# Rotary attention inside a state-space block: four heads of keys in one projection step, their layout made by DMA

### What is the reference?

```python
h = shift_token(x)
q, k, v = jnp.split(h @ wqkv, 3, axis=-1)
q, k, v = (to_heads(q), to_heads(k), to_heads(v))      # 8 heads of 64
q = l2norm(q) * qs
k = l2norm(k) * ksc
# rotary_xpos, rotate_half(x) = concat([-x2, x1]) of the two halves of a head
q = q * cos * scale + rotate_half(q) * sin * scale
k = k * cos / scale + rotate_half(k) * sin / scale
o = local_attention(q, k, v)      # softmax over this window and the one before
x = x + o @ wo
```

### What was edited?

A key step now takes four heads. The weights' columns are ordered so that its first projection gives the first halves of four heads and its second the second halves; no twin of the key weights is made. VectorE multiplies both banks once by the cosine table and once by the sine table (written in exchanged order), GpSimd adds over two banks, and the result goes to DRAM and back into the layout by pairs of heads that the scores want. A chunk has 2 key steps and then 4 query steps, 12 steps a layer. Key squares are now of both banks at once, and the sums of squares of keys and queries are taken once a chunk, after its last step. The query columns are ordered by members of the two halves, and the twin's columns are neighbours exchanged. The key tables have 4 parts instead of 2, so the tables of a layer grow by half. To make room, the rows of C for the scan are kept in two pieces that alternate, some buffers share space, and the load of layer 1's weights is issued when the scan block's output is there instead of after its layer norm. The places of values, norms and feed-forward pieces among the steps move with the step count.

```diff
-BLOCKS = 2 * PAIRS
-SQUARES = 2 * PAIRS
+QUADS = PAIRS // 2
+BLOCKS = QUADS + PAIRS
+SQUARES = 2 * NC2 * QUADS + PAIRS
...
-VALUES_AT = {8: (0, 1), 9: (2,), 10: (3,), 11: (4,)}
-ACT_NORM_AT = 8
+VALUES_AT = {6: (0, 1), 7: (2, 3), 8: (4,)}
+ACT_NORM_AT = 6
...
-PREPARE_AT = range(11, 17)
+PREPARE_AT = range(7, 13)
...
-            sp.wait_ge(s["batch_ok"], NC2)
+            sp.wait_ge(s["x1_ok"], NC2)
             for dst, src in layer_loads(1):
...
+            def rotated_out(l, ch, Q):
+                width = CCOLS[ch][1] - CCOLS[ch][0]
+                sp.wait_ge(s["raw_ok"], STEPS * l + BLOCKS * ch + Q + 3)
+                sp.dma_start(rotated[l, ch, Q, :, 0:width].rearrange("(p a) n -> p a n", a=2),
+                             rot[:, Q, :, 0:width]).then_inc(rot_out[ch][Q], 16)
+            def rotated_in(l, ch, Q):
+                c0, c1 = CCOLS[ch]
+                sp.wait_ge(rot_out[ch][Q], 16 * (l + 1))
+                sp.dma_start(kT[:, 2 * Q:2 * Q + 2, c0:c1],
+                             rotated[l, ch, Q].rearrange("(a r) n -> r a n", a=2)[:, :, 0:c1 - c0]).then_inc(k_in[ch][Q], 16)
             for l in range(LAYERS):
+                for ch in range(NC2):
+                    for Q in range(QUADS):
+                        rotated_out(l, ch, Q)
+                    for Q in range(QUADS):
+                        rotated_in(l, ch, Q)
...
-                col = (j // PAIRS) * INNER + (j % PAIRS) * P
+                col = 2 * j * P if j < QUADS else INNER + (j - QUADS) * P
...
-                pe.matmul(ps[:, bank + 1, 0:c1 - c0], w_rot[l][:, col:col + P], hs[:, c0:c1],
-                          start=True, stop=True).then_inc(s["qk_ps"], 1)
+                other = w_qkv[l][:, col + P:col + 2 * P] if j < QUADS else w_rot[l][:, col - INNER:col - INNER + P]
+                pe.matmul(ps[:, bank + 1, 0:c1 - c0], other, hs[:, c0:c1], start=True, stop=True).then_inc(s["qk_ps"], 1)
...
+            def norms(l, ch):
+                pe.wait_ge(s["sq_ok"], STEPS * l + (ch + 1) * BLOCKS + 2)
                 width = CCOLS[ch][1] - CCOLS[ch][0]
...
+                for k in range(2):
+                    for Q in range(QUADS):
+                        pe.matmul(ps[Q * GRP:(Q + 1) * GRP, 4 + ch, 0:width], heads[:, 0, :],
+                                  qsq[:, k_squares(ch, Q) + k, 0:width], start=(k == 0), stop=(k == 1),
+                                  skip_group_check=True)
+                    for Q in range(QUADS):
+                        rows = slice((QUADS + Q) * GRP, (QUADS + Q + 1) * GRP)
+                        mm = pe.matmul(ps[rows, 4 + ch, 0:width], heads[:, 1 + k, :], qsq[:, 2 * Q + k, 0:width],
+                                       start=(k == 0), stop=(k == 1), skip_group_check=True)
...
-                dve.tensor_tensor(qrot[:, st % 2, :, 0:c1 - c0], ps[:, 2 * (st % 2):2 * (st % 2) + 2, 0:c1 - c0],
-                                  tables[l][:, t:t + 2, c0:c1], ALU.mult).then_inc(s["halves_ok"], 1)
+                both = ps[:, 2 * (st % 2):2 * (st % 2) + 2, 0:c1 - c0]
+                if j < QUADS:
+                    dve.tensor_tensor(parts[:, st % 2, 0, :, 0:c1 - c0], both, k_tables_s[l][:, 0, :, c0:c1], ALU.mult)
+                    dve.tensor_tensor(parts[:, st % 2, 1, ::-1, 0:c1 - c0], both, k_tables_s[l][:, 1, :, c0:c1],
+                                      ALU.mult).then_inc(s["halves_ok"], 1)
+                else:
+                    dve.tensor_tensor(parts[:, st % 2, 0, :, 0:c1 - c0], both, q_tables_s[l][:, :, c0:c1], ALU.mult)\
+                        .then_inc(s["halves_ok"], 1)
...
-                dve.wait_ge(s["raw_ok"], STEPS * l + ch * BLOCKS + PAIRS + hp + 3)
+                dve.wait_ge(k_in[ch][hp // 2], 16 * (l + 1))
...
+                if j < QUADS:
+                    if ch:
+                        pool.wait_ge(rot_out[0][j], 16 * (l + 1))
+                    elif l:
+                        pool.wait_ge(rot_out[1][j], 16 * l)
+                    pool.tensor_tensor(rot[:, j, :, 0:c1 - c0], parts[:, st % 2, 0, :, 0:c1 - c0],
+                                       parts[:, st % 2, 1, :, 0:c1 - c0], ALU.add).then_inc(s["raw_ok"], 1)
```

More of the change, by code:

```diff
@@ L76 @@
 ATILES = AW // P
-BLOCKS = 2 * PAIRS
-SQUARES = 2 * PAIRS
+QUADS = PAIRS // 2
+BLOCKS = QUADS + PAIRS
+SQUARES = 2 * NC2 * QUADS + PAIRS
+ROTS = 2
 STEPS = NC2 * BLOCKS
@@ L138 @@
                [("wo", 1, 0), ("ag", 0, 0), ("ag", 0, 1), ("dev", 1, 0), ("var", 1, 0), ("ag", 0, 2), ("w2", 0, 0)]]
-FFN_IN_PROJ = {0: [("norm", 1, 0)], 1: [("ag", 1, 0)], 3: [("ag", 1, 1)], 4: [("ag", 1, 2)], 6: [("w2", 1, 0)]}
-VALUES_AT = {8: (0, 1), 9: (2,), 10: (3,), 11: (4,)}
-ACT_NORM_AT = 8
[L144 to L147, removed]
+FFN_IN_PROJ = {0: [("norm", 1, 0)], 1: [("ag", 1, 0)], 2: [("ag", 1, 1)], 3: [("ag", 1, 2)], 5: [("w2", 1, 0)]}
+VALUES_AT = {6: (0, 1), 7: (2, 3), 8: (4,)}
+ACT_NORM_AT = 6
+DVE_NORM_AT = {7: (0, 1), 8: (2, 3)}
+QUERY_NORMS_AT = 9
+INV_AT = {9: (0, 1), 10: (2, 3)}
+SCALED_AT = {10: (0, 1), 11: (2, 3)}
 SUM_AHEAD = min(FFN_IN_ATTN)
 LATE_INV_AT = {1: range(0, 4)}
-PREPARE_AT = range(11, 17)
+PREPARE_AT = range(7, 13)
 WO_BANKS = (5, 4)
@@ L171, in adaln_block @@
     c_rows = nc.dram_tensor("c_rows", (NS, UPRIGHT), F32, kind="Internal").ap()
+    rotated = nc.dram_tensor("rotated", (LAYERS, NC2, QUADS, 2 * P, CW), F32, kind="Internal").ap()
     with ExitStack() as ctx:
@@ L207, in adaln_block @@
         epsv = sb("epsv", [P, 5])
-        heads = sb("heads", [P, 2, GRP])
-        unhead = sb("unhead", [P, P])
+        heads = sb("heads", [P, 3, GRP])
+        unhead = sb("unhead", [P, 2, P])
         mask = sb("mask", [P, 2, BANK], BF16)
-        ARENA = 35700
+        ARENA = 34940
         arena = sb("arena", [P, ARENA])
@@ L275, in layer_weights @@
         def layer_weights(take):
-            return {"qkv": take(3 * INNER), "rot": take(2 * INNER), "o": take(PAIRS * D), "1": take(2 * HID),
-                    "2": take(FB * D), "tables": take(4 * AW)}
+            return {"qkv": take(3 * INNER), "rot": take(INNER), "o": take(PAIRS * D), "1": take(2 * HID),
+                    "2": take(FB * D), "tables": take(6 * AW)}
         used[0] = 0
-        first_weights = sb("first_weights", [P, 3 * INNER + 2 * INNER + PAIRS * D + 2 * HID + FB * D + 4 * AW])
+        first_weights = sb("first_weights", [P, 4 * INNER + PAIRS * D + 2 * HID + FB * D + 6 * AW])
         taken = [0]
@@ L290, in adaln_block @@
         w_2 = [w["2"].rearrange("p (a n) -> p a n", a=FB) for w in weights]
-        tables = [w["tables"].rearrange("p (a n) -> p a n", a=4) for w in weights]
+        k_tables_s = [w["tables"][:, 0:4 * AW].rearrange("p (t a n) -> p t a n", t=2, a=2) for w in weights]
+        q_tables_s = [w["tables"][:, 4 * AW:].rearrange("p (a n) -> p a n", a=2) for w in weights]
         hs = carve(AW)
@@ L300, in adaln_block @@
         vtok = carve3(NWIN, INNER)
[L301 to L305, removed]
+        parts_all = carve(8 * CW)
+        parts = parts_all.rearrange("p (s t a n) -> p s t a n", s=2, t=2, a=2)
+        qcos, qsin = parts[:, :, 0, 0, :], parts[:, :, 0, 1, :]
+        oT = parts_all[:, 0:PAIRS * OWN].rearrange("p (a n) -> p a n", a=PAIRS)
+        rot = carve(ROTS * 2 * CW).rearrange("p (s a n) -> p s a n", s=ROTS, a=2)
+        squares_all = carve(max(SQUARES * CW, 6 * BANK))
+        qsq = squares_all[:, 0:SQUARES * CW].rearrange("p (a n) -> p a n", a=SQUARES)
+        ex, pT, pr = (squares_all[:, 2 * BANK * k:2 * BANK * (k + 1)].rearrange("p (a n) -> p a n", a=2)
+                      for k in range(3))
         nlog = carve(CW)
@@ L329, in adaln_block @@
         c_in = [sem(f"c_in{k}") for k in range(C_PIECES)]
+        rot_out = [[sem(f"rot_out{ch}{Q}") for Q in range(QUADS)] for ch in range(NC2)]
+        k_in = [[sem(f"k_in{ch}{Q}") for Q in range(QUADS)] for ch in range(NC2)]
         mod_loads = [(wmod_s, wmod), (ident[:], k_ident)]
@@ L342, in layer_loads @@
             full = (FB - 1) * P
-            return [(w_qkv[l], wqkv[l]), (tables[l], k_tables),
+            return [(w_qkv[l], wqkv[l]), (weights[l]["tables"], k_tables),
                     (w_o[l], wo[l].rearrange("(a p) n -> p a n", p=P)), (w_1[l], w1[l]),
@@ L349, in adaln_block, with k_squares, members, twin_copy @@
         weights_in, weights_ok = [s["w0_in"], s["w1_in"]], [s["w0_ok"], s["w1_ok"]]
-        def head_halves(w):
-            return w[:, 0:2 * INNER].rearrange("p (h a d) -> p h a d", a=2, d=DH // 2)
+        def k_squares(ch, Q):
+            return PAIRS + 2 * (QUADS * ch + Q)
+        def members(w):
+            return w.rearrange("p (x a) -> p x a", a=2)
+        def twin_copy(l, a):
+            return members(w_rot[l])[:, :, a], members(w_qkv[l][:, INNER:2 * INNER])[:, :, 1 - a]
+        def scaled_table(l, t):
+            return k_tables_s[l][:, :, t, :] if t < 2 else q_tables_s[l][:, t - 2:t - 1, :]
         def table(act, name):
@@ L383, in c_load @@
```

(81 more changed lines are left out.)

17 lines of the change are left out of this document (8 added, 9 removed).

### What does the profiler show before the change?

The page is one execution under the profiler, slowest core; times in us unless marked ns, Lnnn a source line. Parts: engine busy times, 40 slices in busy tenths (PEclk is TensorE's granted clock), DMA queues, the critical chain, the costliest instruction groups (busy, mean ns, idle before and its releaser), DMA issues. The chain is left out here.

```text
span 504.4 us, 7091 instructions; the slowest of 8 cores (498.7 to 504.4 us)
## 1 busy us (share of the span) xinstructions
PE 409.2 (81%) x2120; PEld 255.5 (51%) x2128; DVE 418.7 (83%) x823; ACT 347.9 (69%) x598; POOL 340.3 (67%) x204
## 2 busy tenths in 40 slices
PE   8998367777777777777777777788997998997986
PEld 5645344444444444444444444456556876556864
DVE  1748999999999999999999999945677956577953
ACT  2149378888888888888888888952565842535831
POOL 2140399999999999999999999942552414342410
PEclk9799659999999999999999999997997999997999
DMA  7701663433643535435336433002430000030000
GB/s 205 207 1 30 181 160 127 141 125 124 148 124 121 151 127 135 136 126 148 124 125 147 127 125 125 2 0 68 163 84 1 2 1 1 1 85 0 1 1 23
DMA packets 17032, 46.96 MB, mean 93 GB/s; under 512 B 2402, under 2 KB 5140, under 8 KB 16740
## 3 DMA queue, kind: packets, MB, share of 16 engines
q1 hardware_dynamic: 16532, 46.11, 31.6%
q0 software_dynamic: 176, 0.33, 0.4%
q10 hardware_dynamic: 288, 0.08, 0.1%
HBM read 44.11 MB, written 0.57 MB: 89 GB/s over the span
## 5 line engine op out<-in xcount | busy, mean ns | idle before, releaser
L1450 POOL TENSOR_TENSOR arena<-arena 128x1712 f32<-128x1712 f32 x63 | 242.9, 3856 | 0.0
L1188 DVE TENSOR_TENSOR_SCAN arena<-ps,arena 128x580 f32<-128x580 f32 x128 | 181.1, 1415 | 0.1
L871 ACT ACTIVATE ps<-arena 128x1024 f32<-128x1024 f32 x128 | 143.3, 1119 | 36.5 <-DVE arena L1188 31.8
L569 PE MATMUL ps<-ident,arena 128*128 128x128 f32 x512 | 83.7, 287 | 64.7 <-DVE arena L1188 48.6
L576 PE MATMUL ps<-arena,ident 128*128 128x512 f32 x256 | 132.8, 601 | 0.5 <-ACT arena L881 0.5
L569 PEld LDWEIGHTS ps<-ident,arena 128*128 128x128 f32 x512 | 55.2, 143 | 128.2 <-DVE arena L1188 101.2
L881 ACT ACTIVATE arena<-ps,arena 128x256 f32<-128x256 f32 x256 | 105.0, 460 | 2.1 <-PE ps L569 2.0
L1179 DVE SCALAR_TENSOR_TENSOR arena<-ps,arena 128x444 f32<-128x444 f32 x128 | 75.9, 593 | 0.3
L1508 POOL TENSOR_TENSOR arena<-arena 128x512 f32<-128x512 f32 x18 | 18.8, 1042 | 38.8 <-DVE arena L1314 38.8
L1170 DVE TENSOR_TENSOR arena<-ps,arena 128x168 f32<-128x168 f32 x128 | 41.5, 326 | 1.1 <-PE ps L583 1.0
L583 PEld LDWEIGHTS ps<-arena,ident 128*128 128x128 f32 x128 | 24.6, 192 | 31.2 <-issue 30.8
(11 more groups left out here) (197 smaller groups left out, 570.5 us busy)
## 6 DMA issues: line engine op xcount, KB each, us to landing
arena<-b_rows SPq DMA_DIRECT2D x64, 512.0 KB, 3.9
arena<-c_rows SPq DMA_DIRECT2D x8, 272.0 KB, 6.2
arena<-arena SPq DMA_DIRECT2D x4, 512.0 KB, 5.6
first_weights<-in_k_tables SPq DMA_DIRECT2D x1, 1280.0 KB
arena<-in_k_tables SPq DMA_DIRECT2D x1, 1280.0 KB
first_weights<-in_ffn_wqkv SPq DMA_DIRECT2D x1, 768.0 KB
arena<-in_ffn_wqkv SPq DMA_DIRECT2D x1, 768.0 KB
xT<-in_x SPq DMA_DIRECT2D x2, 256.0 KB, 4.0
```

Of the source, the lines that this page charges most:

```text
L569: mm = pe.transpose(bank[:, b * DI + m * P:b * DI + (m + 1) * P], hst[G % STATES][:, m, tokens], ident[:])
L871: act.activation(decay(m), steps[:, m, :], ACT.Exp, scale=A[:, m, G:G + 1]).then_inc(s["da_ok"], 1)
L1188: dve.tensor_tensor_scan(hst[G % STATES][:, m, :], decay(m)[:, WARM:], dBu[G % 3][:, m, WARM:], start[:, G % 2, m:m + 1], ALU.mult, ALU.ad ...
L1450: pool.tensor_tensor(dBu[G % 3][:, :, EARLY:], du[:, :, EARLY:], row, ALU.mult).then_inc(s["dbp_ok"], 1)
```

### How long did it take before?

| | |
|---|---|
| Time, median of 2 runs | 505.48 us (504.62 to 506.33) |
| Profiled execution | 506.23 us, slowest core's span 504.4 us |
| Spans of the 8 cores | 498.7 to 504.4 us |
| TensorE busy | 409.2 us (81%) |
| VectorE busy | 418.7 us (83%) |
| ScalarE busy | 347.9 us (69%) |
| GpSimd busy | 340.3 us (67%) |

### Did it help?

New time over old: 1.0164, so slower.

The changed kernel takes 513.43 us (median of 11 runs, 511.89 to 514.74), the kernel before 504.80 us (median of 10, 503.42 to 507.60). The ratio is 1.0164, with a 95% interval of 1.0142 to 1.0186: slower by 1.6%, 8.6 us.

The account below looks back on a forecast made before the run. The prediction took TensorE to bound the changed stage, with the new key steps bound elsewhere. Some 4.5 us gained a layer, less 0.7 for sums of squares, left about 3.8, 7.5 in all: 498.0 us, range 493.5 to 502.5.

Parts of the forecast that it names:

- within 2%: Whole kernel: a time within 2% of the kernel before, given a chance of 0.70.
- TensorE bounds the stage, so a saved step is worth its TensorE time: Projections: TensorE sets the pace; four of sixteen steps saved at 1.45 us, up to 5.8 us a layer.
- 3.8 us a layer for the saved steps: Each layer: gain of some 4.5 us, with 0.7 us for sums of squares back on the path, leaves about 3.8.
- VectorE's table multiplications per chunk stayed the same work: Key steps: two multiplications of 0.82 us for four heads, where two steps had one each.
- Gain of a chunk, put at 2.2 us by the shorter series of steps: Each chunk: two key steps replace four of 1.45 us, gaining about 2.2 us instead of 2.9.
- Layer 1's first chunk was treated like the others: Layer 1's projection: the same gain of about 2.2 us a chunk was applied, with no separate term.
- The lengths of the key step's parts: Key step of four heads: VectorE needs 1.65 us in two multiplications of 0.82, GpSimd an estimated 1.6 to 1.9.
- The sums of squares at the end of a chunk: Behind each chunk's last step: sums of squares put 0.7 us a layer back on the path.
- The trip of the keys through DRAM hides: Projections: keys come first in a chunk and are scaled several steps later, so their trip should hide.
- a queue in DMA or on ScalarE: Keys queue behind layer 1's weights, or tables hold ScalarE; GpSimd waits, 5 us a layer lost, ending near 508 us.
- ScalarE's larger table work costs nothing: Tables of each layer: the larger tables run beside other work.
- slower by over 2%: Whole kernel: slower than the kernel before by over 2%, given a chance of 0.05.

### Why was the prediction wrong?

The forecast was 498.0 us, 7.5 us faster, with a range of 493.5 to 502.5; the kernel took 513.4 us against 504.8, 8.6 us slower. The forecast did give 0.70 to "within 2%", where 1.6% slower falls, but it looked for the change on the other side.

**Main cause: the clock of TensorE, which no term of the forecast held.** The first inverse of the key norms (a matmul that spreads them over the channels) now stands behind four projection steps of the second chunk instead of five. TensorE comes to it earlier in the chunk, VectorE finishes the norms later, and TensorE waits 1.5 us, on every core and in both layers; the kernel before had no such wait. Behind it the granted clock falls from 1.00 to 0.50 for about 10 us, on six of eight cores in layer 0 and on all in layer 1, and from the second chunk's first projection to the first scores it takes 23.0 and 23.2 us instead of 18.2 and 18.5. With two useless matmuls put into the wait the clock held, these stretches took 18.6 and 18.7 us, and the kernel 507.97 us instead of 513.4 (1.0043 of the kernel before instead of 1.0164). With the inverses issued one step later, behind five projection steps again, so that a projection stands in the place of the wait, they took 17.6 us and the kernel 506.29 us, the time of the kernel before (ratio 1.0006, 0.9982 to 1.0031). In the reverse direction, the kernel before took 522.0 us when its norms were worked out two steps later: a wait of 3.6 us in the same place, the clock at 0.50 behind it, 8.2 us a layer. The wait does not bring the fall each time: with the keys' trip through DRAM left out, the same 1.5 us wait was followed by 1.00 on six of eight cores in layer 0 and on two in layer 1. The two cores where the clock held behind it in both layers had spans of 501.4 and 502.2 us, the others 504.2 to 511.3 us. The Trainium skill says, on its page "TensorE: Matmul & The Clock Gate", under "What's actually happening", that "the default state is throttled, and activity releases the throttle"; the traces agree in kind, with pairs of projections at 1.44 and 1.27 us behind the wait and at 0.81 and 0.70 on a core whose clock held.

**Step that failed: TensorE bounds the stage, so a saved step is worth its TensorE time.** The forecast took 3.8 us a layer for the saved steps and put the cost of any new TensorE wait, and of the clock behind it, at nothing. In 358 to 368 us of the kernel before TensorE was indeed busy 10.00 of 10 us and VectorE only 5.83. But VectorE's share was uneven: in 364 to 368 and 368 to 372 us, where the norms are worked out, it was already busy 3.84 and 3.74 of 4.00 us beside TensorE's 4.00, so there was little to gain there before VectorE became the limit. In 364 to 368 us of the changed kernel VectorE is busy 3.97 of 4.00 us and TensorE 3.42. VectorE's table multiplications per chunk stayed the same work, as forecast, and its four norm operations of the first chunk grew from 2.23 us (0.43 + 0.52 + 0.98 + 0.30) to 3.21 (0.42 + 1.54 + 0.41 + 0.84). Before, the third of them ran beside an addition of GpSimd; now the second runs beside GpSimd's longer sum over two banks and the fourth beside another addition. From the start of the first to the end of the fourth, with VectorE's other work between them, it is 3.9 us instead of 3.6. Counted from the second chunk's first projection in layer 0 (at 358.50 us before, 357.37 after), the norms are ready at 11.5 us instead of 10.4, and TensorE is ready for the first inverse at 10.1 us instead of 10.6. So the new wait comes more from VectorE, 1.2 us later, than from TensorE, 0.6 us earlier. The timeline of the changed kernel, layer 0:

```profile
365.10 1.54 POOL L1559 TENSOR_TENSOR arena<-arena 128x640 f32<-128x640 f32 x1 [2.08 <-DVE arena L1305]
...
365.39 1.54 DVE L1320 TENSOR_TENSOR arena<-arena 128x260 f32<-128x260 f32 x1
...
368.04 0.84 DVE L1327 TENSOR_SCALAR arena<-arena 128x260 f32<-128x260 f32 x1
```

and the same product (L1260) and last operation (L1267) in the kernel before:

```profile
365.73 0.52 DVE L1260 TENSOR_TENSOR arena<-arena 128x260 f32<-128x260 f32 x1
...
368.55 0.30 DVE L1267 TENSOR_SCALAR arena<-arena 128x260 f32<-128x260 f32 x1
```

In the changed kernel the product (L1320) ends 0.3 us after GpSimd's sum does. The Trainium skill, page "SBUF — State Buffer", section "SBUF: two separate sides", says that a VectorE operation with two SBUF inputs and a GpSimd operation that reads SBUF exclude each other for a whole instruction; the rows of the sum and the product agree, though no run here took the sum away.

**Gain of a chunk, put at 2.2 us by the shorter series of steps.** Layer 0's first chunk gained 1.7 us (11.3 to 9.6), not far from the forecast. The second chunks, with the clock held by filler, gained nothing (18.6 and 18.7 against 18.2 and 18.5), and 0.6 and 0.9 us with the inverses one step later. Here the term was wrong even without the clock.

**Layer 1's first chunk was treated like the others.** It went from 15.2 to 16.9 us. It ends when the feed-forward work of layer 0 has delivered the second chunk's input, and fewer projection steps don't shorten that. The first key step on VectorE, now two multiplications, stands ahead of the feed-forward norm: TensorE's wait for the feed-forward input grew from 0.7 to 2.1 us, and the clock fell for about 3.5 us behind it. With this wait filled too, the clock held and the stretch took 15.4 us: the fall was 1.5 of the 1.7 us lost, and the rest of the forecast's 2.2 us was not there either. TensorE's waits in layer 1 of the kernel before, then of the changed one:

```profile
PE ps L751 <- DVE fin L1343: 0.7, 1, 0.7
```

```profile
PE ps L799 <- DVE fin L1403: 2.1, 1, 2.1
```

With the feed-forward norm ahead of that key step, and the inverses later, the stretch took 14.4 us and the kernel 504.40 us, which cannot be told from the 506.29 us of the inverses later alone (ratios 0.9989, 0.9969 to 1.0009, and 1.0006, 0.9982 to 1.0031).

**Right or near in the forecast.** The lengths of the key step's parts: two multiplications of 0.82 us, GpSimd 1.66 us (1.6 to 1.9 forecast). The sums of squares at the end of a chunk: at full clock they take 1.1 us in the first chunk and 1.3 in the second, where 0.65 and 0.75 us stood there before, so about 1.0 us more a layer where 0.7 was forecast. The trip of the keys through DRAM hides: without it the kernel took 513.70 us.

**The other side was named for the wrong reason.** The forecast's way to a slower kernel was a queue in DMA or on ScalarE, with 508 us. Neither showed: leaving out the trip gave nothing back, and in both projections of the changed kernel GpSimd's sums waited for VectorE alone. That ScalarE's larger table work costs nothing was not tested by a run of its own. The forecast gave slower by over 2% a chance of 0.05 and named no way in which an emptier TensorE could cost anything.

What stays open: why the same 1.5 us wait leaves the clock up on some cores (two of eight in layer 0 of the changed kernel, six of eight without the trip) and not on others, and where the last of the gain that was forecast stays. The best kernel tried, with the clock repaired in the second chunks and the feed-forward norm moved, is 0.9989 (0.9969 to 1.0009) of the kernel before.

### What carries over to other kernels?

When work is taken from an engine that paced a pipeline, every piece of the hand-made order that was placed to be ready "by then" has to be looked at again: list what TensorE will wait for at its new pace, and move those waits behind other work. Price a new TensorE wait at more than its length: here 1.5 us could cost 4.4 us more behind it through the clock (23.0 against 18.6 us). When a busy engine has fewer instructions and the same or more busy time, compare the mean duration of one shape first.

### What did the runs show of the hardware?

- The clock fell behind a single 1.5 us wait that stood in an otherwise busy stretch and was followed by narrow work (inverses of 32 rows, products of 4 columns). On cores 4 and 5 the same wait in layer 0 was followed by 1.00, and with the keys' trip left out on six of eight cores.
- A fall that is prevented in one place may come in the next: with both waits filled in layer 1, it came behind a wait of 1.7 us for the second chunk's input, and the second chunk took 20.3 us instead of 18.7. With the wait for the norms alone filled, and so no fall in the second chunk, layer 1's attention stage had one on seven cores (on two in the changed kernel), and that rest took 52.6 us instead of 50.0.
- Two matmuls a layer that compute nothing that is used, put into the wait, took the kernel from 1.0164 to 1.0043 of the kernel before (513.4 to 508.0 us).
